# A four-module transformer kernel: bank pairs for maxima from the self lead-in's second group on; the first perceptron's row, second matrix and modulation products placed earlier

## The chip, the cores and the metric

The kernel runs on one core of one Trainium2 chip. The metric is the time of one execution on the device, in microseconds (us); the median of three runs counts. In the profile the engines are PE (matrix products), PEld (its weight loads), DVE (vector), ACT (activations), POOL (general elementwise work) and SP (which only issues DMAs).

## What is computed

Four rows of a batch, each with 1024 tokens of width 256, pass through four modules. L0 is a gated mixture of three experts. L1 is a transformer block: self-attention, cross-attention to 77 context tokens, and a perceptron. L2 is the same with modulation of its layer norms, and L3 is a cross-attention. Cut to what matters here, L1's perceptron and L2's modulation are:

```python
t_sa, t_ca, t_mlp = jnp.split(jnp.silu(t_emb) @ tp_w + tp_b, 3, axis=-1)
h = gelu(layernorm(x, ln2_g, ln2_b) @ w1 + b1) @ w2 + b2
x = x + h + t_mlp[:, None, :]
...
mod = silu(t_emb) @ adaln_w + adaln_b
sh_sa, sc_sa, g_sa, sh_ff, sc_ff, g_ff = jnp.split(mod[:, None, :], 6, axis=-1)
qkv = (_ln(x) * (1.0 + sc_sa) + sh_sa) @ qkv_w + qkv_b
```

Attention has 16 heads of width 16; each softmax subtracts the maximum of its row of scores.

## The kernel before

The program has two loops over the four batch rows: "experts" (L0) and "blocks" (L1 to L3, about 830 us per pass). This case is about the second. `pass_schedule` (L124 to L287) writes the order of one pass as a list of steps, `PASS`, and every engine walks through this list in its own loop and does its part of each step: PE at L870, ACT at L1287, DVE at L1588, POOL at L1786. So one list sets the order on four engines. SP has an order of its own, written out by hand (L571 to L618).

A step's name begins with its module: L1sa, L1ca, L1mlp, L2sa, L2ca, L2mlp, L3ca (sa is self-attention, ca cross-attention, mlp the perceptron). The steps that matter here:

- `N` normalises four token tiles on DVE, `T` transposes them on PE and moves them to SBUF with ACT. In a perceptron ACT makes two copies, a rounded one and a whole one, and POOL subtracts them for the low part.
- `P`, `K`, `V` make projections, stacked keys and queries, and values. `A` is one product of scores that only serves for the maxima; DVE reduces it (L1698 in self-attention, L1695 in cross-attention). `M` transposes the maxima, ACT copies them to `mrow`, and SP writes them beside the queries. `S` is a product of scores that ACT exponentiates (L1378), `PV` the product with the values.
- `R` is a row of 256 that is added to all tokens (time embedding and biases), made by matrix products and copied by DVE to `rrow` (L1613). `add` on POOL adds it to `x`.
- `up` is a slice of a perceptron's first matrix product (six 128x512 products each, 16 slices), `o` a quarter of the last product. `split` on POOL (L1813 to L1822) divides W1 or W2 into a rounded part and a rest, 128x2048 each.
- `mod` (L946 to L955) multiplies L2's modulation matrix by one column: 32 products with one column each.

PSUM has eight banks. A step that takes a bank waits until the engine named as the bank's owner has read what lay there (`take`, L633). In cross-attention and perceptron small steps alternate over banks 0 and 1 (maxima over 0, 1, 6, 7), and single ones over 2 to 5. In self-attention `shared` (L882) hands out banks 0 to 6: an `A` needs two neighbouring banks. Until the first `S` of the module, pairs may lie anywhere; from then on, until the last `A`, pairs come from (0, 1) and (2, 3) and single steps from 4, 5 and 6. Always the choice is the pair or bank least recently used.

The self-attention lead-in interleaves the 16 `A` steps of the first group (g, n) = (0, 0) with `P` and `K` steps; then come the first `A` of the second group, `M`, two more `K`, `R`, three `A`, and the first `S`. Up to the sixth lap (a lap is one unit of `S`, `V` or `PV`) three `A` are issued per lap, later two.

Before the change, L1mlp's `R` stands in the tail of L1ca between `T 0` and `N 1` (L263), W2 is split on POOL between the second and third slice of L1mlp's second half (L267), and L2sa's `mod` stands between its fifth and sixth slice (L268). SP loads W2 into slot 3, over the matrix that `R` multiplies, once `R` is done (L599).

Of the kernel before, what the change touches and what calls it, by code (L numbers as in the profile page):

```python
# [29 lines left out]
ALU = mybir.AluOpType  # L30
AX = mybir.AxisListType

P = 128
B, N, D, S = 4, 1024, 256, 77
KC = D // P
NT = N // P
# [4 lines left out]
GH = 4  # L41
# [82 lines left out]
def pass_schedule():  # L124
# [83 lines left out]
    def cross_lead(tag, before):  # L208

        first, then = projections("q", 0)  # L210
        if before:
# [8 lines left out]
            put(tag, ("N", 1), ("K", "aaaa", "q", 0, 0), then, ("R",))  # L220
        else:
# [3 lines left out]
    def cross_attention(tag, follow, before):  # L225
# [14 lines left out]
        if follow:  # L240
            put(follow, ("split", "W1"), *[("split", "W2")] * (follow == "L2mlp"))
# [21 lines left out]
        put(follow, ("T", 0), ("R",), ("N", 1), ("T", 1), *[("up", 0, m) for m in range(FM)])  # L263

    def mlp(tag, follow):
        put(follow, *[("context",)] * (follow == "L3ca"))
        put(tag, ("add",), ("up", 1, 0), ("up", 1, 1), *[("split", "W2")] * (tag == "L1mlp"), *[("up", 1, m) for m in range(2, 5)])  # L267
        put(follow, ("mod",))  # L268
        put(tag, *[("up", 1, m) for m in range(5, FM)], ("o", 0))
        put(follow, *[("cT",)] * (follow == "L3ca"))  # L270
        put(tag, ("o", 1))
        put(follow, ("N", 0))
        put(tag, ("o", 2), ("o", 3))
# [65 lines left out]
def build(nc, T, M):  # L339
    ctx = ExitStack()  # L340
    with ctx:
# [206 lines left out]
        def _(sp):  # L548
# [22 lines left out]
            with sp.Fori(0, B) as it:  # L571
# [26 lines left out]
                stack_maxima("L1ca")  # L598
                sp.wait_ge(mm_done, upto(mm_done, ("row", "L1mlp")))  # L599
                sp.dma_start(W2, wide(T["L1_w2"])).then_inc(slot_loaded[3], M.add(slot_loaded[3], "L1mlp", LOADED))  # L600
                sp.wait_ge(mm_done, upto(mm_done, ("L1ca", "o", 3)))
# [24 lines left out]
        def _(pe):  # L626
# [236 lines left out]
            begun, asked = set(), {t: 0 for t in KIND}  # L863
            M.open("blocks")
            with pe.Fori(0, B) as it:
# [4 lines left out]
                for name in PASS:  # L870
# [11 lines left out]
                    def shared(kind):  # L882


                        count = 2 if kind in ("A", "OT") else 1
                        if tag in begun and asked[tag] < GROUPS * NH * TPH * GH:
                            among = (0, 2) if count == 2 else (4, 5, 6)
                        else:
                            count = 2 if kind == "A" else 1
                            among = range(8 - count)  # L890
# [17 lines left out]
                    def single():  # L908
                        if not alone:
                            if kind == "S":  # L910
                                begun.add(tag)
# [498 lines left out]
        def _(dve):  # L1410
# [172 lines left out]
            with dve.Fori(0, B) as it:  # L1583
# [4 lines left out]
                for name in PASS:  # L1588
# [12 lines left out]
                    elif kind == "R":  # L1601
# [9 lines left out]
                        else:  # L1611
                            dve.wait_ge(mm_done, upto(mm_done, ("row", tag)))
                            dve.tensor_copy(rrow[:], ps[:, M.where(("row", tag)), 0:D]).then_inc(dve_done, M.add(dve_done, ("row", tag)))  # L1613
# [118 lines left out]
        def _(pool):  # L1732
# [49 lines left out]
            with pool.Fori(0, B) as it:  # L1782
# [3 lines left out]
                for name in PASS:  # L1786
# [9 lines left out]
                    elif kind == "add":  # L1796
# [5 lines left out]
                        pool.tensor_tensor(x[:], xin[:] if tag == "L1sa" else x[:], rrow[:].unsqueeze(1).to_broadcast([P, NT, D]), ALU.add  # L1802
# [86 lines left out]
```

## Time and profile before

| What | Value |
|---|---|
| three runs | 3952.02, 3957.89, 3979.65 us; median 3957.89 us |
| the profiled execution | 3953.06 us, of which the profile's span is 3951.3 us |
| mean granted clock of PE in it | 0.952 of full speed |
| busy: PE, ACT, DVE, POOL | 3597.5, 2329.0, 2209.8, 846.1 us |

A row of the timeline gives start, length, engine, line, output and inputs, shapes, count, and in brackets the idle time before it and what ended it. A row of the windows view gives, for a stretch, each engine's busy time with its number of instructions, then the granted clock of PE as a share of 2.4 GHz (so 0.50 is 1.2 GHz), the DMA share and GB/s. Matrix products overlap: the length of one row can run past the start of the next, so distances are taken from start to start.

### The profile page before, as it was taken

How to read it: one execution, taken by the hardware profiler on the slowest of the kernel's cores; microseconds unless marked ns; L12 is line 12 of the kernel's file. 1: busy time of each engine (PE TensorE's matmuls, PEld its weight loads, DVE VectorE, ACT ScalarE, POOL GpSimd, SP SyncE). 2: the span in 40 equal slices, each digit the busy share in tenths (PEclk: the TensorE clock that was granted, in tenths of full speed). 3: DMA queues.
4: the chain of work that ended last, by engine and by line, in shares of the span. 5: the costliest groups of instructions: out<-in, count | busy, mean ns of one | idle time of the engine just before them, and what ended most of it. 6: DMA issues, size and time to landing. Idle time of an engine off the chain costs nothing.

```text
span 3951.3 us, 66010 instructions
## 1 busy us (share of the span) xinstructions
PE 3597.5 (91%) x20057; PEld 2086.6 (53%) x20057; DVE 2209.8 (56%) x3560; ACT 2329.0 (59%) x4082; POOL 846.1 (21%) x550
## 2 busy tenths in 40 slices
PE   7999997998899989989998989998989899899998
PEld 5776774346534644356435643464347443563366
DVE  3333345853585448743864568436844576438654
ACT  2333335775577456765676457746774567647764
POOL 3322232005101410024004210141023100340051
PEclk8999998998999989999999999999998999999999
DMA  3001002001000110001001010000001100100010
GB/s 132 19 14 33 32 1 74 2 28 33 12 2 12 33 44 1 18 12 43 1 2 34 12 44 2 28 33 12 2 12 33 44 1 17 34 22 2 2 33 23
DMA packets 70783, 92.78 MB, mean 23 GB/s; under 512 B 9227, under 2 KB 57934, under 8 KB 70350
## 3 DMA queue, kind: packets, MB, share of 16 engines
q1 hardware_dynamic: 40958, 63.40, 4.8%
q10 hardware_dynamic: 29520, 25.39, 2.1%
q8 instruction: 182, 2.98, 0.3%
q14 instruction: 123, 1.01, 0.1%
HBM read 77.96 MB, written 9.50 MB: 22 GB/s over the span
## 4 chain that ended last, share of the span: by engine, by line
issue 80%; POOL 17%; PE 2%; DVE 0%; POOLq 0%; ACT 0%; DMA 0%; SPq 0%; ACTq 0%; DVEq 0%
POOL hidl L1811 3%; POOL hidl L1776 3%; POOL x L1802 2%; POOL ql L1829 2%; POOL small L1736 2%; PE ps L631 2%; POOL hTl L1743 1%; POOL kl L1829 1%; POOL W2h L1820 1%; POOL W1h L1820 1%; POOL W1l L1822 0%; POOL W2l L1822 0%; DMA sel_in<-in_sel 0%; PE ps L1094 0%; DVE tok L1429 0%
## 5 line engine op out<-in xcount | busy, mean ns | idle before, releaser
L1378 ACT ACTIVATE probs<-ps 128x512 f32<-128x512 f32 (+1 forms) x2176 | 1188.0, 636 | 360.6 <-PE ps L631 359.2
L1698 DVE TENSOR_REDUCE mxh<-ps 128x2 f32<-128x1024 f32 x1024 | 1204.1, 1220 | 238.1 <-PE ps L631 234.7
L631 PE MATMUL ps<-probs,v 128*32 128x512 f32 (+1 forms) x4864 | 655.3, 611 | 6.3 <-ACT probs L1378 6.3
L631 PE MATMUL ps<-qs,ks 64*128 64x512 f32 x2048 | 617.4, 478 | 17.9 <-DVE mxh L1698 17.9
L631 PEld LDWEIGHTS ps<-qs,ks 64*128 64x128 f32 x2048 | 263.3, 186 | 583.7 <-ACT probs L1378 454.6
L1736 POOL TENSOR_TENSOR small<-small 128x4 f32<-128x4 f32 x66 | 68.2, 1034 | 2065.2 <-DVE small L1423 2065.2
L631 PE MATMUL ps<-ks,qs 64*128 64x512 f32 x2048 | 386.6, 441 | 53.0 <-DVE mxh L1698 42.5
L631 PEld LDWEIGHTS ps<-ks,qs 64*128 64x128 f32 x2048 | 193.5, 186 | 215.5 <-DVE mxh L1698 160.3
L631 PE MATMUL ps<-hT,slot 128*128 128x512 f32 x448 | 233.7, 653 | 24.8 <-ACT hT L1161 9.2
L631 PE MATMUL ps<-slot,hT 128*128 128x256 f32 x896 | 231.1, 406 | 9.3 <-ACT hT L1389 9.3
L1346 ACT ACTIVATE qs<-ps,cols 128x512 fp32r<-128x512 f32 x288 | 180.3, 690 | 96.3 <-PE ps L631 95.8
L1695 DVE TENSOR_REDUCE mx<-ps 128x4 f32<-128x312 f32 x384 | 166.9, 478 | 117.4 <-PE ps L631 113.6
L631 PEld LDWEIGHTS ps<-slot,hT 128*128 128x128 f32 x896 | 171.7, 199 | 62.0 <-issue 24.6
L1776 POOL TENSOR_TENSOR hidl<-hid,hidh 128x512 fp32r<-128x512 f32 x96 | 128.5, 1345 | 325.7 <-ACT hid L1245 325.7
L631 PEld LDWEIGHTS ps<-probs,v 128*32 128x32 f32 (+1 forms) x4864 | 96.1, 108 | 157.6 <-issue 86.6
L1723 DVE RECIPROCAL rc<-ps 128x16 f32<-128x16 f32 x160 | 40.6, 254 | 245.0 <-PE ps L1094 245.0
L1829 POOL TENSOR_TENSOR ql<-whole,qh 128x512 fp32r<-128x512 f32 x80 | 102.0, 1275 | 286.7 <-ACT whole L1331 286.7
L1811 POOL TENSOR_TENSOR hidl<-hid,hidh 128x512 fp32r<-128x512 f32 x128 | 161.1, 1292 | 9.6 <-ACT hid L1396 8.9
L1094 PE MATMUL ps<-ident,ow 128*128 128x128 f32 x640 | 103.8, 285 | 59.0 <-DVE ow L1713 24.1
L1242 ACT ACTIVATE hidh<-ps,cols 128x512 fp32r<-128x512 f32 x96 | 66.4, 692 | 150.5 <-PE ps L631 150.4
L1664 DVE TENSOR_TENSOR x<-x,ps 128x512 f32<-128x512 f32 x80 | 55.0, 687 | 175.2 <-PE ps L631 175.2
L631 PE MATMUL ps<-W2h,hidh 128*128 128x256 f32 x512 | 145.2, 284 | 0.0
(220 smaller groups left out, 6116.3 us busy)
## 6 DMA issues: line engine op xcount, KB each, us to landing
slot<-in_L_w SPq DMA_DIRECT2D x8, 1024.0 KB, 7.0
slot<-in_L_fc_w SPq DMA_DIRECT2D x8, 1024.0 KB, 5.2
adw<-in_L_adaln_w SPq DMA_DIRECT2D x4, 1536.0 KB, 6.4
xin<-in_x ACTq DMA_DIRECT2D x5, 1024.0 KB, 5.7
x_after_block<-x ACTq DMA_DIRECT2D x20, 256.0 KB, 2.3
xin<-x_after_block ACTq DMA_DIRECT2D x5, 1024.0 KB, 5.5
ew<-in_L_e_w SPq DMA_DIRECT2D x6, 768.0 KB, 12.3
x<-in_x ACTq DMA_DIRECT2D x4, 1024.0 KB, 7.4
```

The source lines that it names most:

```text
L631: return pe.matmul(out, lhsT, rhs, start=start, stop=stop)
L1094: ins = pe.transpose(ps[:, a, i * P:(i + 1) * P], ow[:, o:o + P], ident[:])
L1346: ins = act.activation(qs[:, pair, n * HALF:(n + 1) * HALF], ps[:, b, :], ACT.Identity, bias=qs_rows)
L1378: ins = act.activation(dst, src, ACT.Exp, scale=SCALE)
L1695: dve.tensor_reduce(mx[:, z, t, j0:j0 + GH], ps[:, a, 0:GH * SP_].rearrange("p (j s) -> p j s", s=SP_), AX.X, ALU.max, negate=True).then_i ...
L1698: dve.tensor_reduce(mxh[:, z, t, j // 2, j % 2, :], ps[:, a:a + 2, :], AX.X, ALU.max, negate=True).then_inc(dve_done, M.add(dve_done, name))
L1736: pool.tensor_tensor(rstd[:, tt], ve[:, tt], nhalf[:, tt], ALU.pow).then_inc(pool_done, M.add(pool_done, (tag, "rstd", h)))
L1776: pool.tensor_tensor(hidl0[:, (E * n + e) % 2, m % 4, :], hid0[:, m % 4, :], hidh0[:, (E * n + e) % 2, m % 4, :].bitcast(F32), ALU.subtrac ...
L1802: pool.tensor_tensor(x[:], xin[:] if tag == "L1sa" else x[:], rrow[:].unsqueeze(1).to_broadcast([P, NT, D]), ALU.add).then_inc(pool_done, ...
L1811: pool.tensor_tensor(hidl[:, n, m, :], hid[:, n, m, :], hidh[:, n, m, :].bitcast(F32), ALU.subtract).then_inc(pool_done, M.add(pool_done, ...
L1820: pool.tensor_tensor(hi[:], w, zero.unsqueeze(2).to_broadcast(w.shape), ALU.add).then_inc(pool_done, M.add(pool_done, name + ("hi",)))
L1829: pool.tensor_tensor(lo[:, c, part], whole[:, whole_of(name)[0], 0:kn], hi[:, c, part].bitcast(F32), ALU.subtract).then_inc(pool_done, M.a ...
```

## The change

Four things change.

1. In `shared`, the rule for pairs (0, 1) and (2, 3) holds as soon as 16 `A` steps have been asked for, so from the second group's first `A`, and not from the first `S`. While it holds, an `R` also takes a pair.
2. L1mlp's `R` is issued at the end of L1ca's lead-in, right behind L1ca's own `R`. DVE copies it to `grow` in place of `rrow`, and L1mlp's `add` reads `grow`. SP's load of W2 moves ahead of the stores of L1ca's maxima.
3. W2 of L1mlp is split in L1ca, right behind W1, as L2mlp's already is in L2ca.
4. L2sa's `mod` moves from between two slices of L1mlp's second half to the tail of L1ca, between `T 0` and `T 1` of L1mlp, where the `R` stood.

```diff
@@ -218,6 +218,8 @@
             put(tag, ("N", 1), ("K", "aaaa", "q", 0, 0), then, ("R",))
+            if tag == "L1ca":
+                put("L1mlp", ("R",))
@@ -238,7 +240,7 @@
         if follow:
-            put(follow, ("split", "W1"), *[("split", "W2")] * (follow == "L2mlp"))
+            put(follow, ("split", "W1"), ("split", "W2"))
@@ -260,12 +262,15 @@
-        put(follow, ("T", 0), ("R",), ("N", 1), ("T", 1), *[("up", 0, m) for m in range(FM)])
+        put(follow, ("T", 0), *[("R",)] * (follow == "L2mlp"), ("N", 1))
+        if follow == "L1mlp":
+            put("L2sa", ("mod",))
+        put(follow, ("T", 1), *[("up", 0, m) for m in range(FM)])
...
-        put(tag, ("add",), ("up", 1, 0), ("up", 1, 1), *[("split", "W2")] * (tag == "L1mlp"), *[("up", 1, m) for m in range(2, 5)])
-        put(follow, ("mod",))
+        put(tag, ("add",), ("up", 1, 0), ("up", 1, 1), *[("up", 1, m) for m in range(2, 5)])
+        put(follow, *[("mod",)] * (follow == "L3ca"))
@@ -595,9 +600,9 @@
-                stack_maxima("L1ca")
                 sp.wait_ge(mm_done, upto(mm_done, ("row", "L1mlp")))
                 sp.dma_start(W2, wide(T["L1_w2"])).then_inc(slot_loaded[3], M.add(slot_loaded[3], "L1mlp", LOADED))
+                stack_maxima("L1ca")
@@ -882,8 +887,8 @@
-                        count = 2 if kind in ("A", "OT") else 1
-                        if tag in begun and asked[tag] < GROUPS * NH * TPH * GH:
+                        count = 2 if kind in ("A", "R", "OT") else 1
+                        if TPH * GH <= asked[tag] < GROUPS * NH * TPH * GH:
                             among = (0, 2) if count == 2 else (4, 5, 6)
@@ -1610,7 +1613,8 @@
-                            dve.tensor_copy(rrow[:], ps[:, M.where(("row", tag)), 0:D]).then_inc(dve_done, M.add(dve_done, ("row", tag)))
+                            dve.tensor_copy(grow[:] if tag == "L1mlp" else rrow[:], ps[:, M.where(("row", tag)), 0:D]
+                                            ).then_inc(dve_done, M.add(dve_done, ("row", tag)))
@@ -1799,7 +1803,7 @@
-                        pool.tensor_tensor(x[:], xin[:] if tag == "L1sa" else x[:], rrow[:].unsqueeze(1).to_broadcast([P, NT, D]), ALU.add
+                        pool.tensor_tensor(x[:], xin[:] if tag == "L1sa" else x[:], (grow if tag == "L1mlp" else rrow)[:].unsqueeze(1).to_broadcast([P, NT, D]), ALU.add
```

The banks that follow from this, at the places that count: in L1sa's lead-in the last three `A` before the first `S` lie on (0, 1), (4, 5), (2, 3) before and on (0, 1), (2, 3), (0, 1) now; the first two `S` lie on 6 and 4 before and on 5 and 6 now. In L2sa's, the three lie on (2, 3), (0, 1), (4, 5) before and on (0, 1), (2, 3), (0, 1) now, with `S` on 6 and 4 in both. The `R` of L1sa takes 6 before and (2, 3) now, the two rows of L2sa's take 4 and 5 before and (0, 1) and (2, 3) now. In L1ca's lead-in, `T 1` uses 0 then 1 before, and 1 then 0 now, where bank 0 holds the fourth `A`. In L1mlp, `T 0` uses 0 then 1 before with `R` on 0; now it uses 1 then 0, with `mod` on 0.

PE before the change, from L1ca's last products (first row) to L1mlp's first slice; `rows` with `scond` are `R`'s operands, and the transposes of `tok` are `T 0` and `T 1`:

```order
L631 MATMUL ps<-slot_97,hT 128x256 x8
L930 REGISTER_ALU
L931 MATMUL ps<-ident,tok 128x128 x4
L930 REGISTER_ALU
L931 MATMUL ps<-ident,tok 128x128 x4
L940 REGISTER_ALU
L631 MATMUL ps<-slot_99,scond 128x256 x2
L631 MATMUL ps<-rows,ident 128x256 x2
L927 REGISTER_ALU
L930 REGISTER_ALU
L931 MATMUL ps<-ident,tok 128x128
```

PE after the change at the same place; `scond` with `adw` is `mod`:

```order
L636 MATMUL ps<-slot_97,hT 128x256 x8
L933 REGISTER_ALU
L934 MATMUL ps<-ident,tok 128x128 x4
L933 REGISTER_ALU
L934 MATMUL ps<-ident,tok 128x128 x4
L953 REGISTER_ALU
L955 ISA
L636 MATMUL ps<-scond,adw 128x1 x16
L930 REGISTER_ALU
L933 REGISTER_ALU
L934 MATMUL ps<-ident,tok 128x128
```

The `R` between the two transposes has gone, and the sixteen one-column products of `mod` (32 passes in the trace) stand in its place.

PE after the change at the end of L1ca's lead-in, from the last `P` (hT with slot_97) to the first `A` (kz with qs):

```order
L636 MATMUL ps<-hT,slot_97 128x512 x2
L943 REGISTER_ALU
L636 MATMUL ps<-slot_99,scond 128x256 x2
L636 MATMUL ps<-rows,ident 128x256 x2
L636 MATMUL ps<-slot_99,scond 128x256 x2
L636 MATMUL ps<-rows,ident 128x256 x2
L1030 REGISTER_ALU
L1031 REGISTER_ALU
L636 MATMUL ps<-kz,qs 128x156 x2
```

Before, only one pair of rows (`slot_99,scond` and `rows,ident`) stood there; the second pair is L1mlp's `R`.

POOL before the change in L1ca, from L1ca's `add` over W1's split to the next module's first norm (`small`):

```order
L1802 TENSOR_TENSOR x<-x,rrow 128x2048
L1816 ISA
L1819 ISA
L1820 TENSOR_TENSOR W1h<-slot_98,small 128x2048
L1821 ISA
L1822 TENSOR_TENSOR W1l<-slot_98,W1h 128x2048
L1735 REGISTER_ALU
L1736 TENSOR_TENSOR small<-small 128x4
```

POOL after the change in the same stretch:

```order
L1806 TENSOR_TENSOR x<-x,rrow 128x2048
L1820 ISA
L1823 ISA
L1824 TENSOR_TENSOR W1h<-slot_98,small 128x2048
L1825 ISA
L1826 TENSOR_TENSOR W1l<-slot_98,W1h 128x2048
L1820 ISA
L1824 TENSOR_TENSOR W2h<-slot_99,small 128x2048
L1825 REGISTER_ALU
L1826 TENSOR_TENSOR W2l<-slot_99,W2h 128x2048
L1739 REGISTER_ALU
L1740 TENSOR_TENSOR small<-small 128x4
```

W2's two instructions now stand ahead of the norm of L1mlp's first half, in POOL's queue, and no longer among the slices of L1mlp.

## Rows read from the trace of the kernel before

**Rows 1.** The page, first part: busy time of PE and others.
```profile
PE 3597.5 (91%) x20057; PEld 2086.6 (53%) x20057; DVE 2209.8 (56%) x3560; ACT 2329.0 (59%) x4082; POOL 846.1 (21%) x550
```
**Rows 2.** Windows from `R` to third `V`: block 0's two lead-ins, sum of all eight.
```profile
670.26:686.92 16.66, 12.67 (x53) 8.05 (x52) 9.56 (x11) 8.00 (x14) 4.51 (x1) 0.90 0.01 1
1048.65:1067.37 18.72, 14.08 (x53) 8.52 (x51) 9.88 (x10) 8.14 (x14) 4.50 (x1) 0.82 0.00 0
...
sum 142.88, PE 108.19 PEld 66.97 DVE 77.73 ACT 64.78 POOL 36.07; mean PE 13.52 PEld 8.37 DVE 9.72 ACT 8.10 POOL 4.51
```
**Rows 3.** Timeline of PE, block 0, L1sa's lead-in (qs,ks: `S`; ks,qs: `A`; slot,hT: `V`).
```profile
675.29 0.71 PE L631 MATMUL ps<-qs,ks 64*128 64x512 f32 x1 [1.81 <-DVE mxh L1698]
675.93 3.40 PE L631 MATMUL ps<-slot,hT 128*128 128x256 f32 x8
...
681.31 0.50 PE L631 MATMUL ps<-ks,qs 64*128 64x512 f32 x2 [1.09 <-DVE mxh L1698]
...
682.13 1.99 PE L631 MATMUL ps<-slot,hT 128*128 128x256 f32 x8
684.05 0.50 PE L631 MATMUL ps<-qs,ks 64*128 64x512 f32 x2
```
**Rows 4.** Timeline of DVE, block 0: row copy and maxima in L1sa, maxima in L2sa.
```profile
672.38 0.42 DVE L1613 COPY rrow<-ps 128x256 f32<-128x256 f32 x1 [2.39 <-PE ps L631]
...
672.89 3.47 DVE L1698 TENSOR_REDUCE mxh<-ps 128x2 f32<-128x1024 f32 x3
...
1051.21 3.49 DVE L1698 TENSOR_REDUCE mxh<-ps 128x2 f32<-128x1024 f32 x3
```
**Rows 5.** Timeline of PE, block 0, L2sa's lead-in: the second `S`.
```profile
1054.75 0.79 PE L631 MATMUL ps<-qs,ks 64*128 64x512 f32 x1 [2.66 <-DVE mxh L1698]
```
**Rows 6.** Windows: plain slices of L1mlp; then around `mod`, sum of four blocks.
```profile
957.90:968.10 10.20, 10.20 (x46) 8.45 (x45) 0.00 (x0) 9.64 (x17) 10.20 (x7) 1.00 0.00 0
...
sum 51.22, PE 45.48 PEld 38.53 DVE 1.45 ACT 16.16 POOL 50.91; mean PE 11.37 PEld 9.63 DVE 0.36 ACT 4.04 POOL 12.73
```
**Rows 7.** Timeline of PE, block 0: `mod`.
```profile
969.92 4.78 PE L631 MATMUL ps<-scond,adw 128*128 128x1 f32 x32 [1.43 <-ACT hid L1396]
```
**Rows 8.** Windows from L1mlp's `R` to its first slice: sum of four blocks.
```profile
sum 21.74, PE 18.38 PEld 11.94 DVE 6.86 ACT 4.33 POOL 10.82; mean PE 4.60 PEld 2.99 DVE 1.72 ACT 1.08 POOL 2.70
```
**Rows 9.** Timeline of PE, block 0, the same stretch: `R`, `T 1`, first slice.
```profile
943.70 1.13 PE L631 MATMUL ps<-slot,scond 128*128 128x256 f32 x4 [1.54 <-ACT whole L1171]
...
947.40 2.30 PE L931 MATMUL ps<-ident,tok 128*128 128x128 f32 x8 [0.84 <-DVE tok L1429]
949.35 0.78 PE L631 MATMUL ps<-hTh,W1h 128*128 128x512 f32 x1
```
**Rows 10.** Timeline of ACT, block 0: whole copies of `T 0` in L1mlp.
```profile
942.88 1.44 ACT L1171 ACTIVATE whole<-ps,cols 128x512 f32<-128x512 f32 x2
```
**Rows 11.** Windows, L1ca's lead-in from its `R` to the next `K`, block 0.
```profile
880.91:886.68 5.77, 5.42 (x34) 4.22 (x32) 3.90 (x10) 2.71 (x4) 1.26 (x1) 1.00 0.08 26
```
**Rows 12.** Timeline of PE in it: first `A`; the `A` behind `T 1`.
```profile
882.92 1.49 PE L631 MATMUL ps<-kz,qs 128*128 128x156 f32 x8
...
886.39 0.45 PE L631 MATMUL ps<-kz,qs 128*128 128x156 f32 x2 [0.22 <-ACT hT L1161]
```
**Rows 13.** Timeline of DVE in it: the first four maxima.
```profile
883.41 1.85 DVE L1695 TENSOR_REDUCE mx<-ps 128x4 f32<-128x312 f32 x4
```
**Rows 14.** Timeline of POOL, block 0: W1's split, next norm; W2's split (first part) in L2ca.
```profile
904.56 4.59 POOL L1822 TENSOR_TENSOR W1l<-slot,W1h 128x2048 fp32r<-128x2048 f32 x1
...
937.00 1.02 POOL L1736 TENSOR_TENSOR small<-small 128x4 f32<-128x4 f32 x1 [27.85 <-DVE small L1423]
...
1286.28 3.59 POOL L1820 TENSOR_TENSOR W2h<-slot,small 128x2048 fp32r<-128x2048 f32 x1
```
**Rows 15.** Timeline of DVE, block 0, L2ca, beside W2's split.
```profile
1287.20 0.69 DVE L1713 COPY ow<-ps 128x512 f32<-128x512 f32 x1 [1.73 <-PE ps L631]
```
**Rows 16.** DMA issues: the loads of W1 and W2 of L1, KB, us to landing.
```profile
slot<-in_L_w SPq DMA_DIRECT2D x8, 1024.0 KB, 7.0
```

More of the change, by code:

```diff
@@ L862, in _ @@
             used = [0] * 7
-            begun, asked = set(), {t: 0 for t in KIND}
+            asked = {t: 0 for t in KIND}
             M.open("blocks")
@@ L909, in single @@
                         if not alone:
-                            if kind == "S":
-                                begun.add(tag)
                             return shared(kind)
```

## Prediction

> **What bounds the kernel now.** I read the page first: PE is busy for 91% of the span and no other engine for more than 59% [rows 1]. So the end moves only with what PE does or waits for, and a wait on PE is worth its own length, unless the next wait on PE swallows it. There is a second way to lose PE time: after some waits its granted clock falls from 1.00 to 0.50, and the dense products that follow take twice as long until it is back. So for each edit I looked, in the timeline of PE, for the waits around it, and in the windows view for the length and the clock of the whole stretch in all four blocks. The order of the work, with the bank of each step, then says which wait is left.
>
> **The two lead-ins of self-attention (edit 1).** Before the second `S` PE waits 1.81 us in L1sa [rows 3] and 2.66 us in L2sa [rows 5], both times for a maximum. The cause is a bank: that `S` gets bank 4, which one of the last three `A` filled as part of the pair (4, 5). In L1sa it is the second of them, in L2sa the third. DVE starts these maxima at 672.89 and takes 3.47 us for three, so the second ends at 675.20 [rows 4], and the `S` starts 0.09 us later [rows 3]. Behind it the clock is low: the `V` at 675.93 takes 3.40 us, the one at 682.13 takes 1.99 [rows 3]. The windows from `R` to the third `V` show a clock of 0.90 and 0.82 in block 0, and 142.88 us for all eight lead-ins [rows 2].
>
> After the change the two first `S` find free banks; what waits is the third `A`, for the first maximum, because pairs alternate over (0, 1) and (2, 3). In L1sa the first maximum ends at 672.89 + 3.47/3 = 674.05, seen by PE at 674.14. From such a release to the next `V` takes 682.13 - 681.31 = 0.82 us (the same sequence: an `A`, two `S`, a `V`) [rows 3]. So `V` starts at 674.96, 4.70 us behind the `R` at 670.26 [rows 2], in place of 675.93. In L2sa: 1051.21 + 3.49/3 = 1052.37 [rows 4], 1052.46 on PE, `V` at 1053.28, 4.63 us behind the `R` at 1048.65 [rows 2]. From there a lap takes 684.05 - 682.13 = 1.92 us for `V` and 686.92 - 684.05 = 2.87 us to the next one [rows 2, 3], with its wait of 1.09 us for the third `A`, which stays, since there are still only two pairs. Two laps are 9.58 us. At full clock a lead-in is then 14.28 us (L1sa) or 14.21 us (L2sa): 4 x 28.49 = 113.96 us against 142.88, **28.9 us less**. Were the clock as low as before, only the earlier release is left: 675.93 - 674.96 = 0.97 us, and in L2sa (1054.75 + 0.64 to its `V`, as in L1sa) 1055.39 - 1053.28 = 2.11 us: 4 x 3.08 = 12.3 us. These are the two ends. I take a quarter of the lead-ins as still slowed, at 1.4 us each (3.40 - 1.99): 26.1 us. The row copy now stands in the way too, as the pair (2, 3) is `R`'s: it ends at 672.80 [rows 4], before the first maximum, so it costs nothing more.
>
> **`mod` leaves the slices of L1mlp (edit 4, first half).** From the last product before `mod` to the first with W2 the four blocks take 51.22 us [rows 6]. It holds a wait of 1.43 us, because `mod` takes a bank that ACT is still reading, and `mod` itself [rows 7]; the rest above plain slices is low clock behind it. What stays are 19 products of a slice. In a plain stretch 46 rows, 45 steps, take 10.20 us, 0.227 us each [rows 6]; 19 are 4.31 us. So 51.22 - 4 x 4.31 = **34.0 us go**. What is late next? ACT needs 9.64 of 10.20 us in that stretch [rows 6], just less than PE. POOL is busy throughout (10.20 of 10.20), yet the last product waits on nothing today although POOL has W2's split inside; without its 8.2 us (below) POOL ends that much earlier, and PE only about 6.6 (34.0/4 less the delay of the next part).
>
> **`mod` goes to the tail of L1ca (edit 4, second half).** From `R` to the first slice it takes 21.74 us in four blocks [rows 8], 5.4 each. `R` waited for the first whole copy of `T 0`: 942.88 + 0.72 = 943.60, and it started at 943.70 [rows 9, 10]. `mod` lies on the bank of the second copy, which ends at 944.32, so it starts 0.72 us later than `R` did. It lasts about 4.6 us, the row's 4.78 less its overlap with the next [rows 7]; the clock at either place is not known in advance, so half and one and a half times the row (2.4 and 7.2) are the bounds. Then `T 1`, 949.35 - 947.40 = 1.95 us, as it is there now [rows 9]. Sum 7.3, four times 29.2: **7.5 us more**, between -1.5 and 17.7 by these bounds; I take the row's own value. `N 1` on DVE is no longer behind `R`'s copy, but that gains nothing, since `mod` is on PE until then.
>
> **`R` goes to L1ca's lead-in (edit 2).** PE is busy there for 5.42 of 5.77 us at full clock [rows 11], so little hides it. `R` takes 882.92 - 880.91 = 2.01 us [rows 11, 12]. Behind it the maxima start later by that and by the second copy on DVE: 884.93 + 0.10 + 0.42 = 885.45, four take 1.85 us [rows 13] and end at 887.30. `T 1` now uses bank 0 second, which holds the fourth `A`, so its second half waits until 887.37 and ends near 887.8. That is about 0.7 us more than `R` alone. The second `A` behind it lies on that bank again and waits for ACT's copy, where before only the fourth did, for 0.22 us [rows 12]; I add another 0.2. Sum 2.0 + 0.7 + 0.2 = **2.9 us per block, 11.6 us**; the least is `R` alone, 8.0, the most about 17, if in each block the waits also let the clock fall for 1.4 us, the loss seen in L1sa.
>
> **W2 (edit 2, 3).** The load takes 7.0 us [rows 16]. SP issues it behind the row at 884.9, so it lands near 892, before W1's split ends at 909.15 [rows 14]. W2's split then runs for about 8.2 us (3.59 for the first part, and 4.59 for the second, as W1's has the same size [rows 14]) until about 917. POOL's next work is at 937.00 after 27.85 us of idling [rows 14]: it costs nothing. DVE works beside it on the heads' sums.
>
> On this last point the trace comes first: in L2ca W2's first part runs at 1286.28 for 3.59 us, and a DVE copy that starts at 1287.20 beside it takes 0.69 us [rows 14, 15]. The Trainium skill, SBUF — State Buffer, section Who interferes with whom, says that DVE and GpSimd share a pair of ports and that the one that comes second is fully blocked when a DVE instruction has two SBUF inputs or runs in a two-port mode. By that rule a DVE step in L1ca could be held for as long as one part of the split. The trace of L2ca, where DVE does the same steps on PSUM, shows no such hold.
>
> **The sum.** -26.1 - 34.0 + 7.5 + 11.6 = -41.0 us. New low-clock stretches in L1ca (half the blocks, 1.4 us each) give back 2.8: **-38 us**. The profiled execution took 3953.06 us for a span of 3951.3, so 3915. That execution is 4.83 us below the median of the runs shown, 3957.89; I keep its own time as the base.
>
> **The rivals.**
> - The clock stays low in the lead-ins. For: a wait of about 1 us and one for the row copy remain close together. Against: the wait of 1.09 us in the next lap leaves `V` at 1.99 us [rows 3]. Then edit 1 gives 12.3 us in place of 26.1: 3929 us.
> - All goes well: `R` costs only itself, no low clock anywhere new: -28.9 - 34.0 + 7.5 + 8.0 = -47.4, 3906 us.
> - DVE bounds the lead-in, and what the `S` gains the next third `A` gives back. For: its waits all name DVE. Against: DVE is busy for 9.56 of 16.66 us [rows 2]. Then edit 1 gives nothing: -34.0 + 19.1 = -15, 3938 us.
> - Slower: W2 lands late on POOL's queue. The split stands ahead of L1mlp's norm; if SP's load still went out only near 944, as it does now, the split would end near 944 + 7.0 + 8.2 = 959, and the norm of 937.00 would wait 22 us in each block: +88 - 38, 4003 us. It decides from the point where the load is issued later than about 922 (937 - 8.2 - 7.0). SP's order speaks against it: ahead of the load stand only two loads that L1sa's end releases.
>
> **How the numbers follow.** My forecast has 0.42, the low clock 0.25, the good case 0.2, DVE 0.1, the late W2 0.03. The range 3899 to 3932 takes in the first three, with some 6 us for slow-clock stretches elsewhere that move by chance, and leaves out the last two. A measurement of this kernel can tell about 1% from no change; that is 3918 against the median. Below lie the good case and most of the forecast, with a little of the low clock: 0.53. Slower by over 1%: 0.03. Within: 0.44.
>
> **What would show it.** Right: the second `S` no longer waits in the lead-ins, the third `A` before it waits about 1 us, and the eight windows from `R` to the third `V` sum to about 114 to 120 us; no `mod` in L1mlp's slices, PE's gap there gone; `mod` behind `T 0` after 2.3 us of idling; the next `K` of L1ca's lead-in about 8.7 us behind the first `R`; POOL's splits of W1 and W2 one behind the other, with idling ahead of the norm. Wrong: a wait of `T 0` for POOL's norm in L1ca's tail, a clock of 0.8 in the lead-ins, waits of the last product for POOL, or of a second `A` lap for DVE that are longer than 1.09 us.

## The result, and the profile after

| | runs | median, us | lowest to highest |
|---|---|---|---|
| before | 14 | 3970.36 | 3951.25 to 3987.41 |
| after | 14 | 3942.73 | 3924.45 to 3959.85 |

The ratio is 0.9926, interval 0.9904 to 0.9947: the change gains 0.74%, 27.6 us by the medians. Forecast were 38 us and a time of 3915. The time lies outside the range of 3899 to 3932, for two separate reasons: the effect is some 10 us smaller, and the base was too low, since the profiled execution of before (3953.06) was 17.3 us under the median of 14 runs. The profiled execution of after is the opposite: 3959.85 us is the slowest of its 14. The two profiles therefore can't be compared by their spans (3951.3 and 3958.0), only stage by stage.

The time of a run goes with its clock: after's 14 runs lie close to one line of time against mean granted clock, from 3924.45 us at 0.959 to 3959.85 at 0.948.

The page of after; PE stays the only full engine, as in [rows 1]:

```profile
PE 3615.4 (91%) x20057; PEld 2096.7 (53%) x20057; DVE 2211.1 (56%) x3560; ACT 2328.7 (59%) x4082; POOL 845.5 (21%) x550
```

The windows of after from `R` to third `V`, answering to [rows 2] (columns as there):

```profile
678.09:694.18 16.09, 13.02 (x54) 8.15 (x52) 9.57 (x11) 7.89 (x14) 4.52 (x1) 0.89 0.01 2
...
1510.23:1524.65 14.42, 11.35 (x53) 7.06 (x52) 9.57 (x11) 7.87 (x14) 4.54 (x1) 1.00 0.01 2
...
sum 123.80, PE 99.18 PEld 61.79 DVE 77.95 ACT 63.09 POOL 36.20; mean PE 12.40 PEld 7.72 DVE 9.74 ACT 7.89 POOL 4.52
```

The eight lead-ins are 19.1 us shorter than [rows 2]. Two kinds stand side by side: 14.4 us at clock 1.00, the length forecast (14.28), and 16 us at 0.89. The timeline of PE in the first of them, answering to [rows 3]:

```profile
681.99 0.50 PE L636 MATMUL ps<-ks,qs 64*128 64x512 f32 x2 [0.80 <-DVE mxh L1702]
682.33 0.67 PE L636 MATMUL ps<-qs,ks 64*128 64x512 f32 x2
682.93 3.65 PE L636 MATMUL ps<-slot,hT 128*128 128x256 f32 x8
...
688.56 0.50 PE L636 MATMUL ps<-ks,qs 64*128 64x512 f32 x2 [1.09 <-DVE mxh L1702]
...
689.37 1.99 PE L636 MATMUL ps<-slot,hT 128*128 128x256 f32 x8
```

The `S` at 682.33 waits for nothing, and the third `A` before it waits 0.80 us. `V` starts 4.84 us behind `R` (forecast 4.70), yet takes 3.65 us: the clock fell here as it had before. Behind the next wait, 1.09 us for the third `A` of the first lap (688.56), `V` takes 1.99 us. The granted clock, the number before the last two, shows the same: 0.50 in the stretch of the slow `V`, 1.00 from there to the third `V`, with both waits of 1.09 us in it.

```profile
683.00:686.30 3.30, 3.30 (x8) 2.45 (x8) 1.20 (x2) 0.86 (x2) 2.24 (x1) 0.50 0.00 0
686.40:694.18 7.78, 5.60 (x30) 3.48 (x29) 5.59 (x5) 4.29 (x9) 0.00 (x0) 1.00 0.01 2
```

L1ca's lead-in in after, the window from `R` to the next `K`, answering to [rows 11]:

```profile
888.43:897.02 8.59, 7.39 (x42) 5.39 (x40) 3.81 (x10) 2.82 (x4) 1.26 (x1) 1.00 0.37 126
```

And the timeline of PE in it, answering to [rows 12]:

```profile
894.76 0.66 PE L934 MATMUL ps<-ident,tok 128*128 128x128 f32 x4 [0.51 <-DVE mx L1699]
...
896.28 0.90 PE L636 MATMUL ps<-kz,qs 128*128 128x156 f32 x6 [0.68 <-ACT hT L1164]
```

8.59 us in place of 5.77, with the two waits that the prediction named: `T 1`'s second half for the fourth maximum, the `A` behind it for ACT's copy. Forecast were 8.7.

The tail of L1ca in after, PE's timeline from `T 0`'s second half to the first slice, answering to [rows 9]:

```profile
951.97 0.66 PE L934 MATMUL ps<-ident,tok 128*128 128x128 f32 x4 [0.34 <-DVE x L1668]
954.91 6.03 PE L636 MATMUL ps<-scond,adw 128*128 128x1 f32 x32 [2.28 <-ACT whole L1174]
960.80 1.95 PE L934 MATMUL ps<-ident,tok 128*128 128x128 f32 x8
962.40 0.78 PE L636 MATMUL ps<-hTh,W1h 128*128 128x512 f32 x1
```

`mod` starts after 2.28 us of idling, as forecast (2.3), but takes 5.9 us from its start to that of `T 1`, not 4.6.

POOL in after, answering to [rows 14]: W2's two parts stand behind W1's, with 19.78 us of idling ahead of the norm, so the move of W2 costs nothing there.

```profile
919.44 3.60 POOL L1824 TENSOR_TENSOR W2h<-slot,small 128x2048 fp32r<-128x2048 f32 x1
923.12 4.57 POOL L1826 TENSOR_TENSOR W2l<-slot,W2h 128x2048 fp32r<-128x2048 f32 x1
947.46 1.02 POOL L1740 TENSOR_TENSOR small<-small 128x4 f32<-128x4 f32 x1 [19.78 <-DVE small L1426]
```

The slices of L1mlp no longer hold `mod`. To compare the kernels there, I cut every block at two marks that exist in all of them: from `T 0`'s first transpose to the 48th product of the slices (the "head"), and from there to L2sa's `R` (the "slices"). The windows of before, first the head and then the slices, of each a block and the sum of four:

```profile
940.56:961.30 20.74, 18.02 (x72) 13.73 (x71) 3.90 (x15) 15.11 (x23) 12.79 (x11) 0.84 0.32 102
...
sum 82.93, PE 72.05 PEld 54.85 DVE 15.59 ACT 60.91 POOL 51.95; mean PE 18.01 PEld 13.71 DVE 3.90 ACT 15.23 POOL 12.99
...
1793.91:1879.89 85.98, 80.31 (x432) 58.07 (x431) 34.18 (x60) 40.42 (x66) 37.92 (x24) 0.96 0.08 25
...
sum 345.14, PE 322.48 PEld 232.62 DVE 136.79 ACT 161.76 POOL 151.82; mean PE 80.62 PEld 58.15 DVE 34.20 ACT 40.44 POOL 37.95
```

The same of after:

```profile
951.02:974.98 23.96, 21.33 (x96) 18.52 (x95) 5.81 (x18) 15.45 (x23) 13.32 (x11) 0.79 0.14 44
...
sum 95.74, PE 85.23 PEld 74.11 DVE 23.25 ACT 61.56 POOL 52.78; mean PE 21.31 PEld 18.53 DVE 5.81 ACT 15.39 POOL 13.20
...
1804.03:1884.94 80.91, 76.66 (x400) 52.86 (x399) 33.83 (x56) 40.37 (x66) 29.69 (x22) 0.96 0.08 27
...
3474.37:3551.98 77.61, 73.31 (x400) 52.04 (x399) 33.82 (x56) 40.37 (x66) 30.23 (x22) 1.00 0.09 28
sum 316.91, PE 299.84 PEld 209.97 DVE 135.30 ACT 161.49 POOL 119.34; mean PE 74.96 PEld 52.49 DVE 33.83 ACT 40.37 POOL 29.84
```

The head grew by 12.8 us, the slices shrank by 28.2. Where no low clock falls into them (the row at 1.00), the slices take 77.61 us in place of 86: 8.4 a block, 33.5 in four, which is the forecast's 34.0. In the other blocks some of it is lost again to low clock that was not there before.

### The profile page after: what moved, and what is told of

The parts are those of the page before. It is cut to its first block, busy times and chain, and to the rows that moved or that the text cites. A ratio compares the mean times of both kernels' runs of the same rounds, so it can differ in the third digit from the quotient of the medians.

```text
span 3958.0 us, 66006 instructions
## 1 busy us (share of the span) xinstructions
PE 3615.4 (91%) x20057; PEld 2096.7 (53%) x20057; DVE 2211.1 (56%) x3560; ACT 2328.7 (59%) x4082; POOL 845.5 (21%) x550
## 4 chain that ended last, share of the span: by engine, by line
issue 79%; POOL 17%; PE 3%; DVE 0%; POOLq 0%; ACT 0%; DMA 0%; SPq 0%; ACTq 0%; DVEq 0%
POOL hidl L1780 3%; PE ps L636 3%; POOL hidl L1815 3%; POOL x L1806 2%; POOL ql L1833 2%; POOL small L1740 2%; POOL kl L1833 1%; POOL hTl L1747 1%; POOL W2l L1826 1%; POOL W2h L1824 1%; POOL W1h L1824 1%; DMA sel_in<-in_sel 0%; DVE tok L1432 0%; PE ps L1097 0%; POOLq L1832 0%
## 5 line engine op out<-in xcount | busy, mean ns | idle before, releaser
L636 PEld LDWEIGHTS ps<-hT,slot 128*128 128x128 f32 x448 | 86.2, 209 | 118.4 <-issue 76.4
## 6 DMA issues: line engine op xcount, KB each, us to landing
ew<-in_L_e_w SPq DMA_DIRECT2D x6, 768.0 KB, 12.2
```

The costliest lines, as they stand in the source:

```text
L636: return pe.matmul(out, lhsT, rhs, start=start, stop=stop)
```

## The experiments

Two theories were weighed. One: the forecast's parts are right and only the clock's luck differs, in the base and in the stages that the change leaves alone. The other: three parts were priced wrongly, because waits that stay let the clock fall. The table holds, for each kernel's profiled execution, the sums over the four blocks of the stages that the change touches (differences of starts in PE's timeline; "row" is L1ca's lead-in from `R` to the next `K`), and everything else from the first `R` to the end of PE's last product. Times and ratios stand with each experiment; a ratio is the time of the edited kernel over that of the kernel before, measured beside it, with its 95% interval in brackets.

| kernel | lead-ins | row | head | slices | all else |
|---|---|---|---|---|---|
| before | 142.8 | 23.2 | 82.9 | 345.1 | 2683.4 |
| before again (x_before) | 141.9 | 23.2 | 83.8 | 343.8 | 2688.8 |
| after | 123.8 | 35.4 | 95.7 | 316.9 | 2703.8 |
| after again (x_after) | 122.3 | 35.4 | 95.4 | 315.2 | 2686.6 |
| e1_pairs | 124.7 | 23.1 | 82.9 | 342.3 | 2692.4 |
| e23_row_w2 | 143.8 | 36.4 | 80.5 | 343.6 | 2690.5 |
| e234_no_pairs | 146.3 | 36.4 | 80.5 | 311.6 | 2682.7 |
| m1_mod_in_slices | 149.3 | 23.2 | 84.6 | 340.3 | 2691.6 |
| i1b_free_bank | 122.2 | 35.2 | 81.2 | 315.1 | 2683.5 |
| i5_third_a | 101.7 | 35.3 | 95.8 | 311.9 | 2681.8 |
| b1_all | 93.4 | 23.2 | 79.5 | 309.9 | 2694.6 |

Where the code of a stage is the same, the first four columns mostly repeat within 3 us from profile to profile; the exception is the lead-ins with the old rule for pairs, from 141.9 to 149.3. The last one moves by more than 20, though in before, after, the two repeats and the first three experiments its code hardly differs (in i5_third_a and b1_all it holds the later laps, in b1_all the moved row too).

### The two kernels once more

x_before has no edit.

> The kernel before, unchanged, to get a second profile and the granted clock of more of its executions. Theory 'base': the profiled execution of 3953 us was one with an unusually high clock (0.952), and the usual one takes about 3970; then the mean clock of most executions lies at 0.944 to 0.949 and the new profile shows more low-clock time from the first R of L1 on than the 288 us of the old one, in code that is the same. Rival 'drift': the clock is the same 0.952 and the time differs for another reason (DMA, the first part). Ratio 0.998 to 1.002 by both.

Ratio 1.0011 (0.9994 to 1.0028), median 3963.08 in 12 runs, profiled at 3957.48 with clock 0.951. The 28 runs of before on that chip had a median of 3962.65. Its profile shows 297 us at the lower clock from the first `R` on, in place of some 287 (from the windows view in half-microsecond steps). So the base theory holds in part: 3953.06 was a low draw, by 10 us beside these 28 runs and by 17 beside the first 14. Its clock was not unusual, though. Only 4 of the 12 runs lie at the theory's 0.944 to 0.949, the others at 0.950 to 0.952, with a mean of 0.949; the two at 0.952 took 3956 and 3957 us.

x_after has no edit against the changed kernel.

> The changed kernel once more, on the chip of the next three, for a second profile. Ratio 0.9926 again (0.991 to 0.995). If the first profile (clock 0.948, the slowest of its runs) was only unlucky in code that the change leaves alone, the clock is 0.952 to 0.957 now and the low-clock time of the stages from L2sa's third V to the next block's R falls from 184 us towards 150, while the eight lead-ins stay at 122 to 126 us and the stretch from T 0 of L1mlp to its 48th product at about 24 us a block.

Ratio 0.9942 (0.9922 to 0.9962), median 3936.64, clock of the profiled run 0.954. The touched stages came back within 2 us each; "all else" fell by 17 us. The first profile of after was an unlucky one in code that the change leaves alone. The touched stages alone, as means of two profiles each, give -19.3 + 12.2 + 12.2 - 28.4 = -23.3 us; the two measured ratios, 0.9926 and 0.9942, are -29 and -23 us of some 3965.

### Edit 1 alone (e1_pairs)

The kernel before, with

```diff
-                        count = 2 if kind in ("A", "OT") else 1
-                        if tag in begun and asked[tag] < GROUPS * NH * TPH * GH:
+                        count = 2 if kind in ("A", "R", "OT") else 1
+                        if TPH * GH <= asked[tag] < GROUPS * NH * TPH * GH:
```

> Edit 1 alone (the pairs). By the prediction's sum -26 us, ratio 0.9934, six of eight lead-ins at full clock. By the trace of the changed kernel, in which the eight windows from R to third V fell from 142.8 to 123.8 us, -19 us, ratio 0.9952. By the rival that only the earlier release is gained, -12 us, ratio 0.997. By the rival that DVE bounds it, 0, ratio 1.000.

Ratio 0.9957 (0.9938 to 0.9977), 17 us. That is near the -19 of the trace; the forecast's -26 (0.9934) lies just outside. The windows show why:

```profile
1507.50:1521.93 14.43, 11.37 (x54) 7.07 (x52) 9.57 (x11) 7.89 (x14) 4.53 (x1) 1.00 0.01 2
...
2714.31:2731.47 17.16, 14.27 (x54) 8.74 (x52) 9.92 (x10) 8.00 (x14) 4.51 (x1) 0.80 0.00 0
...
sum 124.68, PE 100.27 PEld 62.41 DVE 77.92 ACT 63.26 POOL 36.19; mean PE 12.53 PEld 7.80 DVE 9.74 ACT 7.91 POOL 4.52
```

Five of eight are slowed, as in after; in x_after four are. The forecast had two.

### Edits 2 and 3 alone (e23_row_w2)

The changed kernel without edit 1, with `mod` back between the slices:

```diff
-        if follow == "L1mlp":
-            put("L2sa", ("mod",))
...
-        put(follow, *[("mod",)] * (follow == "L3ca"))
+        put(follow, ("mod",))
```

> Edits 2 and 3 alone: L1mlp's row in L1ca's lead-in, W2 loaded and split in L1ca, mod still between the slices of L1mlp. By the prediction +11.6 us in the lead-in less 0 to 4 us that the tail gains without the row: +8 to +12, ratio 1.002 to 1.003. Rival: the row's leaving lets T 1 start when DVE has its tiles, and the clock is up when the slices begin: 0, ratio 1.000.

Ratio 1.0058 (1.0038 to 1.0078): slower by 23 us, more than every theory had. The row's stage costs 13.2 us. But the head, now without row or `mod`, gains only 2.4 to 3.3: in the tail the row had been all but hidden, 0.6 to 0.8 us a block. So edit 2 is a loss of about 10 us by stages. The rest of the 23 is not found in the touched stages; the mean clock of the six runs was 0.947, of before's 28 runs 0.950, and I leave open whether that comes from the edit.

### Edits 2 to 4 without edit 1 (e234_no_pairs)

The changed kernel with the old rule in `shared`.

> Edits 2, 3 and 4 without edit 1. By the prediction -34.0 + 7.5 + 11.6 = -15 us, ratio 0.996. By the trace of the changed kernel (lead-in of L1ca +12, tail and head of L1mlp +12, slices -28): -4 us, ratio 0.999. If mod in the tail costs more clock than it saves among the slices: above 1.000. The ratio of e1_pairs times this one should give the whole change's 0.9926 if the edits add up.

Ratio 0.9955 (0.9938 to 0.9972), 18 us faster; the trace's reading of -4 was wrong, and even the forecast's -15 was not too much. The timeline of PE in the tail shows what differs from after:

```profile
955.03 0.66 PE L936 MATMUL ps<-ident,tok 128*128 128x128 f32 x4 [0.35 <-DVE x L1670]
955.52 4.15 PE L636 MATMUL ps<-scond,adw 128*128 128x1 f32 x32
...
960.20 1.98 PE L936 MATMUL ps<-ident,tok 128*128 128x128 f32 x7 [0.21 <-DVE tok L1434]
961.83 0.78 PE L636 MATMUL ps<-hTh,W1h 128*128 128x512 f32 x1
```

`mod` starts at once, and ends when DVE's tiles for `T 1` are nearly there. The head is 80.5 us, what it takes with neither row nor `mod` in it. Without edit 1 `mod` in the tail is free; it belongs to L2sa, so `shared` gives its bank, and edit 1's rule moves that bank to the one that `T 0` holds. Beside e23_row_w2, the move of `mod` is worth a ratio of 0.9955 / 1.0058 = 0.990, some 41 us; 32 of them show in the slices (343.6 to 311.6). Edit 1 and edits 2 to 4 together would give 0.9957 x 0.9955 = 0.991; the whole change measures 0.9926 and 0.9942. The next experiment but one asks whether the bank is what is missing.

### `mod` in the slices on a free bank (m1_mod_in_slices)

The kernel before, with

```diff
-                        b, banks = small()
+                        small()
+                        b, banks = 6, (6,)
```

> The kernel before with nothing changed but mod's bank: still between the fifth and the sixth slice of L1mlp, on bank 6, which is free, in place of a bank that ACT still reads. It tells what of the 32 to 34 us that leave the slices with mod is its bank wait (4 x 1.43 = 5.7 us), what mod itself (4 x 4.56 = 18.2 us), and what the clock behind them (some 9 us). If the clock falls for the wait, both go: -15 us, ratio 0.996, and the stage from the 48th product to L2sa's R has less than 10 us of low clock in place of 27 to 30. If it falls for the one-column products, only the wait goes: -6 us, ratio 0.9985, low clock as before.

Ratio 0.9990 (0.9968 to 1.0012), slices 340.3 us: only the wait goes. `mod` now starts without one, as its row in PE's timeline shows (32 rows of the trace for the sixteen products of the program):

```profile
988.03 3.63 PE L631 MATMUL ps<-scond,adw 128*128 128x1 f32 x32
```

The windows, in order, in `mod`, behind it, and ahead of it:

```profile
988.00:991.50 3.50, 3.50 (x33) 3.47 (x32) 0.00 (x0) 1.40 (x3) 3.50 (x4) 1.00 0.00 0
992.40:995.40 3.00, 3.00 (x9) 2.32 (x8) 0.00 (x0) 1.27 (x2) 2.92 (x2) 0.50 0.02 5
981.00:988.00 7.00, 7.00 (x32) 5.82 (x31) 0.00 (x0) 6.54 (x11) 7.00 (x4) 1.00 0.00 0
```

PE is busy without a gap from 981 on, and the clock still falls from 1.00 to 0.50 behind the 3.6 us of one-column products. It does so in all four blocks, and in all four of e1_pairs, where `mod` starts without a wait too. That answers which of the two lets it fall: `mod` alone is enough, and where `mod` is not among them (after, e234_no_pairs) it does not fall among L1mlp's later slices. The Trainium skill, TensorE: Matmul & The Clock Gate, section What's actually happening, says that the gate is set by how busy PE has been recently. By the profile's busy time this stretch does not agree: PE is busy for 3.50 of 3.50 us, and the clock falls behind it.

### `mod` in the tail on a free bank (i1_free_bank, i1b_free_bank)

The changed kernel with the edit of m1; i1_free_bank leaves out the call of `small()`, which shifts the banks of L2sa's lead-in.

> The changed kernel with mod on bank 6, which is free there, in place of bank 0, which T 0's second copy holds. Theory: the loss of edit 4 in the tail is the bank alone, given by edit 1's rule (without edit 1 mod starts at once, and T 0 to the 48th product is 20.1 us a block in place of 23.9). Then mod starts without the 2.28 us of idling, ends before T 1's tiles are ready, and the kernel gains 4 x 3.8 = 15 us on the changed kernel: ratio to before 0.989. Rival: the one-column products themselves cost the clock, wherever they start: 0.9926 as the change.

> The changed kernel with mod on bank 6 while the order of self-attention's banks stays that of the changed kernel (in i1_free_bank it shifted, and L2sa's lead-in lost 1.7 us a block to new waits). Theory: the bank alone makes edit 4's loss in the tail: T 0 to the 48th product takes 20 us a block in place of 23.9, L2sa's lead-in is that of the changed kernel: -15 us, ratio 0.990 to 0.991. Rival: the stage gains, but low clock elsewhere takes it back: 0.994.

i1_free_bank gives 0.9944 (0.9919 to 0.9968): the head fell to 79.9 us, but the slices, which include L2sa's lead-in, took 322.5, with new waits of 0.78 and 0.40 us there. i1b_free_bank gives 0.9898 (0.9863 to 0.9933), head 81.2, slices 315.1. Its tail:

```profile
945.64 0.66 PE L934 MATMUL ps<-ident,tok 128*128 128x128 f32 x4 [0.34 <-DVE x L1669]
946.14 4.24 PE L636 MATMUL ps<-scond,adw 128*128 128x1 f32 x32
950.24 2.53 PE L934 MATMUL ps<-ident,tok 128*128 128x128 f32 x8
952.42 0.78 PE L636 MATMUL ps<-hTh,W1h 128*128 128x512 f32 x1
```

So the bank in the tail cost the change 14 us (head 95.4 to 95.7 against 81.2). By the ratios, what was lacking when edit 1 and edits 2 to 4 were put together is some 6 to 12 us, with intervals of more than 10 us to either side. That agrees with 14 us but does not measure it; the head does.

### The row before the first maxima's transpose (i3_row_at_maxima)

i1_free_bank, with L1mlp's `R` moved:

```diff
-            if tag == "L1ca":
-                put("L1mlp", ("R",))
...
-        put(tag, ("add",), ("M", 0, 0))
+        put(tag, ("add",))
+        if tag == "L1ca":
+            put("L1mlp", ("R",))
+        put(tag, ("M", 0, 0))
```

> As i1_free_bank, and L1mlp's row moved on from L1ca's lead-in to just before the transpose of the first maxima, where PE idles for 0.75 and then 0.57 us. Theory: the row cost 3.3 us a block in the lead-in (13.2 in four), because nothing hides it and T 1 then waits for the fourth maximum; in the new place 0.75 us of its 2.0 are hidden: -13.2 + 5.0 = -8 us on i1, ratio 0.987. Rival: the delay of the maxima's way to the scores costs as much, 0.989; or W2's load, 20 us later, makes POOL's split late for the norm of L1mlp: above i1 by some us in each block.

Ratio 0.9898 (0.9872 to 0.9924), lower than i1_free_bank's 0.9944 by more than the 0.002 expected, though the intervals touch. By stages, from L1ca's `R` to L1mlp's `T 0`, the four blocks take 242.4 us in place of 249.0. At full clock the two places cost nearly the same (60.2 us a block here, 59.8 in the one block of i1b_free_bank that has no low clock in this stretch). What goes is low clock: 3 us of it here, 24 in i1_free_bank. So the theory, that idling hides more of the row here, is not what was shown; the gain came by another way. That the low clock goes with the place of the row is seen again in b1_all and b2_t1_late below, which have the row in this place too and none in this stretch. The ten other profiles, with the row in the tail or in the lead-in, have 17 to 34 us of it. The windows, of each kernel the last block and the sum of four, i1_free_bank first:

```profile
3353.76:3417.51 63.75, 56.56 (x310) 36.28 (x309) 32.13 (x79) 33.42 (x43) 25.58 (x9) 0.92 0.06 20
sum 249.01, PE 219.46 PEld 138.91 DVE 128.22 ACT 133.70 POOL 102.27; mean PE 54.87 PEld 34.73 DVE 32.05 ACT 33.42 POOL 25.57
...
3362.61:3422.85 60.24, 52.89 (x309) 32.56 (x308) 32.04 (x79) 33.59 (x43) 25.58 (x9) 1.00 0.07 21
sum 242.37, PE 213.33 PEld 131.33 DVE 128.20 ACT 134.34 POOL 102.27; mean PE 53.33 PEld 32.83 DVE 32.05 ACT 33.59 POOL 25.57
```

### The third `A` apart (i5_third_a)

The changed kernel, with

```diff
-        more(lead)
+        more(lead - 1)
...
             if u < 3:
                 put(tag, ("V", u + 1))
+            if u < 5:
+                more(lead + 3 * u)
...
-                more(lead + min(3 * (u + 1), 2 * (u + 1) + 4))
+                more(lead + min(3 * (u + 1) - (u < 4), 2 * (u + 1) + 4))
```

> The changed kernel with one of the three A of each early lap of the self-attention put behind V (or before PV) instead of three in a row. Theory: what is left of the lead-ins' loss is the third A, which waits 0.80 us once and 1.09 us four times in each of the eight for a maximum because only two pairs of banks are there; with the A apart the pair has been read by then. -8 x 5.16 = -41 us on the change, ratio 0.982, and with the waits the low clock in the lead-ins goes too (up to 10 us more, 0.980). Rival DVE: its three maxima of 1.16 us a lap set the pace, the waits come back elsewhere: 0.990 to 0.993.

Ratio 0.9876 (0.9850 to 0.9901), 26 us better than x_after beside it. Less than the 41 forecast, since the `A` that is moved comes close to the next two, and waits of 0.85 us remain. The timeline of PE shows one of them:

```profile
685.45 0.50 PE L638 MATMUL ps<-ks,qs 64*128 64x512 f32 x2 [0.85 <-DVE mxh L1704]
```

But all eight lead-ins now stand at clock 1.00, as the windows from `R` to third `V` show:

```profile
678.19:690.91 12.72, 10.93 (x51) 6.90 (x49) 8.52 (x10) 8.16 (x14) 4.54 (x1) 1.00 0.01 2
...
sum 101.74, PE 87.30 PEld 55.15 DVE 68.95 ACT 64.88 POOL 36.32; mean PE 10.91 PEld 6.89 DVE 8.62 ACT 8.11 POOL 4.54
```

So what kept edit 1 from its 28.9 us was for the most part the clock that falls at the wait that it leaves on the third `A`. It is the first of these waits that counts, the 0.80 us right behind `R`. Six profiles hold it (after, x_after, e1_pairs, i1_free_bank, i1b_free_bank, i3_row_at_maxima). In 25 of their 48 lead-ins the clock falls, each time between 3.6 and 5.3 us behind `R`, where this wait ends at 3.9 to 4.0; it never falls behind the waits of 1.09 us in the two laps that follow. i5_third_a takes this first wait away. The waits of 0.85 us that it keeps stand in those later laps, so they don't show that a slightly longer wait is harmless in the first place.

### All together (b1_all, b2_t1_late)

b1_all joins i1b_free_bank's bank, i3's place for the row, and the three `A` of a lap each by itself (one behind the first two `S`, one behind `V` or `PV`, one behind the last two `S`):

```diff
-        more(lead)
+        more(lead - 2)
...
+            if u < 5:
+                more(lead + 3 * u - 1)
             if u < 3:
                 put(tag, ("V", u + 1))
...
                     turn = unit[:2]
+            if u < 5:
+                more(lead + 3 * u)
...
-                more(lead + min(3 * (u + 1), 2 * (u + 1) + 4))
+                more(lead + min(3 * (u + 1) - 2 * (u < 4), 2 * (u + 1) + 4))
```

b2_t1_late also puts `T 1` of L1mlp behind the first two slices:

```diff
-        put(follow, ("T", 1), *[("up", 0, m) for m in range(FM)])
+        late = 2 * (follow == "L1mlp")
+        put(follow, *[("up", 0, m) for m in range(late)], ("T", 1), *[("up", 0, m) for m in range(late, FM)])
```

> i1b_free_bank, with the row before the transpose of L1ca's first maxima, and with the three A of each early lap of self-attention apart (one behind the first two S, one behind V or PV, one behind the last two S). Theory: waits of the lead-ins gone altogether, R to third V 11.9 us each, sum 95 in place of 122 to 124 (i5_third_a, two and one: 101.7); with -15 from the bank and -8 from the row: ratio 0.981 to 0.984. Rival DVE: with three maxima of 1.16 us in laps of 3.5 to 4.3 us it sets the pace, and the sum stays near 101: 0.985 to 0.987.

> As b1_all, and T 1 of L1mlp behind the first two slices in place of ahead of them. Theory: T 1 waits 0.76 us for DVE's tiles behind mod, while the first slice could start (POOL has its low part 0.6 us later): up to 0.7 us a block less, 3 us, ratio 0.0007 lower. Rival: ACT makes T 1's copies among the slices' activations, and the second half or the next slices wait for it: above b1_all by some us.

b1_all: 0.9785 (0.9751 to 0.9818), median 3879.6, faster than both kernels. b2_t1_late: 0.9789 (0.9755 to 0.9824), no difference from b1_all. Between `R` and third `V` PE waits for no maximum any more, only 0.15 us for ACT, as its timeline shows:

```profile
676.63 0.46 PE L641 MATMUL ps<-qs,ks 64*128 64x512 f32 x1
677.24 0.49 PE L641 MATMUL ps<-qs,ks 64*128 64x512 f32 x1 [0.15 <-ACT probs L1387]
677.65 0.50 PE L641 MATMUL ps<-ks,qs 64*128 64x512 f32 x2
```

The windows of b1_all's lead-ins:

```profile
670.52:682.25 11.73, 11.41 (x51) 6.88 (x49) 8.05 (x10) 8.35 (x15) 4.55 (x1) 1.00 0.01 2
...
sum 93.42, PE 90.49 PEld 55.01 DVE 65.79 ACT 66.79 POOL 36.39; mean PE 11.31 PEld 6.88 DVE 8.22 ACT 8.35 POOL 4.55
```

The expected sum was 95, and DVE as the bound is excluded: busy for 8.05 of 11.73 us. The mean clock of its six runs is 0.962 beside before's 0.949 (17 runs).

## Why the prediction was wrong

- **The base.** "I keep its own time as the base" failed. 3953.06 us was one draw from runs that reach from 3951 to 3987. With the median of the 14 runs, 3970.36, the same sum gives 3932; that accounts for 17.3 of the 27.7 us between forecast and measurement. The three runs shown already reached 3979.65.
- **Lead-ins, -26.1; measured -19.3.** The mechanism was right: no wait of the second `S`, 0.80 us on the third `A`, 14.4 us at full clock. The step that failed is "a quarter of the lead-ins as still slowed, at 1.4 us each". In three profiles (after, x_after, e1_pairs) 14 of 24 are slowed, by about 1.65 us each. The argument against it, that the wait of 1.09 us in the next lap leaves its `V` at 1.99, was right about that wait and said nothing on the other: the clock falls where it fell before, at the wait ahead of the first `V`, although that wait is 0.80 us now and was 1.81 in L1sa and 2.66 in L2sa.
- **Slices, -34.0; measured -28.4.** The size is right at full clock (33.5). New low clock in L2sa's lead-in gave some back; the allowance for that, 2.8 us, was put in L1ca only, where one block of four lost 1.0 us in each of the two profiles.
- **Tail, +7.5; measured +12.2.** The bank's wait was right (2.28). The failing step is "I take the row's own value": `mod` takes 5.6 to 6.9 us there in the eight blocks of after and x_after, 6.3 in the mean and not 4.6, because most of it runs at the lower clock. The tile view of `mod` in after (duration of one product in ns: least, median, most):

```profile
L636 PE MATMUL ps<-scond,adw x128: 250/352/353, 954.9 to 3460.8; 128*128 128x1 f32 x128
```

The same in e234_no_pairs, where `mod` starts without the wait:

```profile
L636 PE MATMUL ps<-scond,adw x128: 169/250/353, 955.5 to 3443.3; 128*128 128x1 f32 x128
```

- **Row in the lead-in, +11.6; measured +12.2.** Right, with both waits. What I didn't price by itself is that the row in the tail had cost only 0.6 to 0.8 us a block, so that edit 2 is a loss.
- **W2, 0.** Right, as POOL's rows show. DVE was not held either: in after its copy that starts at 921.72, inside the first part of W2's split, takes 0.69 us, as does the one at 913.75 in before, where POOL idles.
- **Rivals.** The late W2 and DVE as the bound did not occur. The low clock that stays in the lead-ins did, in more than half of them; the forecast of 12.3 us for all of them is the far end.

With the terms as measured the sum is -23.3 us, -0.6%. It stays inside the 1% that a measurement of this kernel can tell, to which the prediction had given a chance of 0.44, and 0.53 to more.

## What to carry to other kernels

A wait that goes is worth its length; the low clock behind it goes too only if no wait stays in the same place. Here a wait of 0.80 us in place of 1.81 still let the clock fall in half of the cases, and a wait of 1.09 us elsewhere, at which it never fell, was no guide. Look at what the next operation still waits for, and part the operations that queue up for the same buffers. When a step moves into a gap, its bank decides whether the gap hides it: read which bank the allocator will give, since a rule changed elsewhere can hand it one that is still being read. And where runs of a kernel spread by 1%, forecast from the median and compare profiles by stages, not by spans.

## What was not expected of the hardware

- The clock fell from 1.00 to 0.50 behind 3.6 us of one-column products in a stretch in which PE was never idle (m1_mod_in_slices).
- The spread between runs of one kernel goes along with the clock: 0.948 to 0.959 is 3959.85 to 3924.45 us in after, and 0.944 to 0.955 is 3986.36 to 3947.23 in 17 runs of before.
- A wait of 0.80 us right behind `R` went with a fall of the clock in 25 of 48 lead-ins, and waits of 1.09 us one and two laps later with none. Why that place, and why only half of the time, was not tried.
